# Three second-layer states by block turns and DRAM, the last layer one group later from group 11 on, and four reordered waits

### What does this kernel compute?

```python
def _gru_cell(inp, h, w_ih, w_hh, b_ih, b_hh):
    gi = inp @ w_ih.T + b_ih
    gh = h @ w_hh.T + b_hh
    i_r, i_z, i_n = jnp.split(gi, 3, axis=-1)
    h_r, h_z, h_n = jnp.split(gh, 3, axis=-1)
    r = jax.nn.sigmoid(i_r + h_r)
    z = jax.nn.sigmoid(i_z + h_z)
    n = jnp.tanh(i_n + r * h_n)
    return (1.0 - z) * n + z * h
...
A = (adj != 0).astype(x.dtype)
h = jnp.maximum(_layernorm(x, axis=-1), 0.0)
for i in range(3):
    m = jnp.einsum('bnd,de->bne', h, weight[i])
    aggr = jnp.einsum('bst,bsd->btd', A, m)
    h = _gru_cell(aggr, h, w_ih, w_hh, b_ih, b_hh)
return x + h
```

### Which lines change?

Three second-layer states, (2, 10) to (2, 12), move from the turned to the bounced states. From group 11 on the last layer's item stands one group further behind the first layer's. The flip of (1, 3) moves from step 8 to step 7. Flips of one step are sorted by bounce number. On VectorE, `nodes0_lo(3)` stands ahead of `mean_and_variance(4)` and of the next group's statistics; at the last item's step `new_state` stands ahead of `reset_part`; and at the last item `kept` and its sum with x are made in halves, one half of `kept` on GpSimd.

```diff
+LATE = 11
 ORDER = ([(1, 0), (1, 1), (1, 2), (2, 0), (1, 3), (2, 1), (3, 0)]
-         + [i for g in range(4, GROUPS) for i in ((1, g), (2, g - 2), (3, g - 3))]
-         + [(2, GROUPS - 2), (2, GROUPS - 1)] + [(3, g) for g in range(GROUPS - 3, GROUPS)])
+         + [i for g in range(4, LATE) for i in ((1, g), (2, g - 2), (3, g - 3))]
+         + [(1, LATE), (2, LATE - 2)]
+         + [i for g in range(LATE + 1, GROUPS) for i in ((1, g), (2, g - 2), (3, g - 4))]
+         + [(2, GROUPS - 2), (3, GROUPS - 4), (2, GROUPS - 1)] + [(3, g) for g in range(GROUPS - 3, GROUPS)])
...
-BOUNCED_STATES = [(1, g) for g in range(3, GROUPS - 1)]
+BOUNCED_STATES = [(1, g) for g in range(3, GROUPS - 1)] + [(2, g) for g in range(LATE - 1, LATE + 2)]
...
-        | {i: 8 if i == (1, 3) else AT[i] + 3 for i in BOUNCED_STATES})
+        | {i: AT[i] + 3 for i in BOUNCED_STATES})
...
             def step(m, back):
-                for what in at_step(FLIP, m - 1):
+                for what in sorted(at_step(FLIP, m - 1), key=BOUNCE_NO.get):
                     read_back(what)
...
-            def kept_part(it):
-                layer, g = it
-                n = AT[it]
+            def last_kept():
+                n = ITEMS - 1
+                g = GROUPS - 1
+                cols = half_of(1)
                 dve.wait_ge(s_z, n + 1)
-                dve.tensor_tensor(kept[:, n % 2, :], z_sb[:, n % 2, :], state[:, layer - 1, g % SLOTS, :],
-                                  ALU.mult).then_inc(s_kept, 1)
+                dve.tensor_tensor(kept[:, n % 2, cols], z_sb[:, n % 2, cols], state[:, LAYERS - 1, g % SLOTS, cols],
+                                  ALU.mult).then_inc(s_kept_last, 1)
+
+            def last_with_x(half):
+                n = ITEMS - 1
+                g = GROUPS - 1
+                cols = half_of(half)
+                if half == 1:
+                    dve.wait_ge(s_kept_last, 1)
+                else:
+                    dve.wait_ge(s_kept, n + 1)
+                dve.wait_ge(s_xt[g % SLOTS], (g // SLOTS + 1) * 16)
+                t = kept[:, n % 2, cols]
+                dve.scalar_tensor_tensor(out=t, in0=t, scalar=1.0 / H_SCALE, in1=x_turned[:, g % SLOTS, cols],
+                                         op0=ALU.mult, op1=ALU.add).then_inc(s_with_x, 1)
...
                 it, b1, b2, _ = back
-                if b2 is not None and it is not None and it != ORDER[-1]:
+                if b2 is not None and it is not None:
                     new_state(b2)
                 if b1 is not None:
                     reset_part(b1)
-                if b2 is not None and b2 != ORDER[-1] and (it is None or it == ORDER[-1]):
+                if b2 is not None and b2 != ORDER[-1] and it is None:
                     new_state(b2)
...
                     norm_moments(g)
+                    if NODES0_LO[3] == m:
+                        nodes0_lo(3)
                     if g in TURNED_FIRST:
                         mean_and_variance(g)
...
-                for g in at_step(NODES0_LO, m):
-                    if g == 3:
-                        nodes0_lo(g)
...
                 if b1 == ORDER[-1]:
-                    kept_part(b1)
-                if b1 is not None and b1[0] == LAYERS:
+                    last_kept()
+                    last_with_x(1)
+                    last_with_x(0)
+                elif b1 is not None and b1[0] == LAYERS:
                     with_x(b1)
...
+                cols = slice(0, N) if it != ORDER[-1] else half_of(0)
+                pool.tensor_tensor(kept[:, n % 2, cols], z_sb[:, n % 2, cols], state[:, layer - 1, g % SLOTS, cols],
                                    ALU.mult).then_inc(s_kept, 1)
```

More of the change, by code:

```diff
@@ L183, in build @@
             sem("s_bias"))
-        s_top = sem("s_top")
+        s_top, s_kept_last = sem("s_top"), sem("s_kept_last")
         s_prod, s_rows, s_wturn, s_whi, s_wlo = (
@@ L324, in step @@
                     store(back[2][1])
-                for what in at_step(FLIP, m):
+                for what in sorted(at_step(FLIP, m), key=BOUNCE_NO.get):
                     write_flipped(what)
@@ L790, in last_result @@
                 dve.wait_ge(s_fresh, n + 1 + half)
-                dve.wait_ge(s_with_x, g + 1)
+                dve.wait_ge(s_with_x, g + 2)
                 dve.wait_ge(s_store[g % SLOTS], g // SLOTS * 16)
@@ L961, in kept_part @@
                 wait_before(pool, s_state, n - 1)
-                pool.tensor_tensor(kept[:, n % 2, :], z_sb[:, n % 2, :], state[:, layer - 1, g % SLOTS, :],
+                cols = slice(0, N) if it != ORDER[-1] else half_of(0)
+                pool.tensor_tensor(kept[:, n % 2, cols], z_sb[:, n % 2, cols], state[:, layer - 1, g % SLOTS, cols],
                                    ALU.mult).then_inc(s_kept, 1)
@@ L972, in step @@
                 _, b1, b2, _ = back
-                if b1 is not None and b1 != ORDER[-1]:
+                if b1 is not None:
                     kept_part(b1)
```

### What did one profiled run look like?

The page is one execution under the profiler, slowest core; times in us unless marked ns, Lnnn a source line. Parts: engine busy times, 40 slices in busy tenths (PEclk is TensorE's granted clock), DMA queues, the critical chain, the costliest instruction groups (busy, mean ns, idle before and its releaser), DMA issues.

```text
span 243.1 us, 4700 instructions
## 1 busy us (share of the span) xinstructions
PE 230.7 (95%) x1479; PEld 120.4 (50%) x1479; DVE 203.0 (84%) x425; ACT 193.4 (80%) x327; POOL 159.7 (66%) x172
## 2 busy tenths in 40 slices
PE   7799989999979999999999999999999999999981
PEld 2444545554435545455455555454454555554530
DVE  2999999799969979797979989797969678585776
ACT  2698878999869888989899898889876786776752
POOL 1857768899865967686877958686748265344420
PEclk9999999999999999999999999999999999999997
DMA  6845340206968566584848485656365452701012
GB/s 221 322 151 163 107 129 4 88 10 179 228 132 145 161 100 179 102 200 100 182 111 175 130 159 146 94 148 104 96 114 144 101 117 43 131 3 43 3 44 86
DMA packets 74425, 29.75 MB, mean 122 GB/s; under 512 B 52640, under 2 KB 64800, under 8 KB 74400
## 3 DMA queue, kind: packets, MB, share of 16 engines
q1 hardware_dynamic: 74112, 28.85, 49.5%
q10 hardware_dynamic: 288, 0.59, 0.7%
HBM read 19.21 MB, written 10.22 MB: 121 GB/s over the span
## 4 chain that ended last, share of the span: by engine, by line
PE 73%; DVE 10%; DMA 6%; ACT 4%; issue 3%; SPq 2%; DVEq 0%; ACTq 0%
PE ps_r L347 7%; PE ps_z L356 7%; PE ps_z L347 7%; PE ps_z L353 7%; PE ps_r L353 7%; PE ps_r L356 7%; PE ps_n L347 4%; PE ps_n L450 4%; PE ps_n L448 4%; PE ps_n L353 4%; PE ps_n L449 4%; PE ps_n L356 4%; PE ps_u L396 3%; PE ps_u L397 3%; PE ps_turn L458 3%
## 5 line engine op out<-in xcount | busy, mean ns | idle before, releaser
L962 POOL TENSOR_TENSOR kept<-z_sb,state 128x512 f32<-128x512 f32 x47 | 59.8, 1273 | 55.8 <-ACT z_sb L557 48.1
L574 ACT ACTIVATE ps_n<-ps_n,w_hid_sb,back_scale 128x512 f32<-128x512 f32 x47 | 35.3, 751 | 32.4 <-PE ps_n L450 32.4
L752 DVE SCALAR_TENSOR_TENSOR ps_n<-z_sb,ps_n 128x512 f32<-128x512 f32 x47 | 32.3, 688 | 25.7 <-ACT ps_n L574 25.6
L968 POOL TENSOR_TENSOR parts<-state,parts 128x512 f16<-128x512 f32 x32 | 37.2, 1163 | 2.2 <-ACT parts L586 2.2
L557 ACT ACTIVATE z_sb<-ps_z,gate_bias,back_scale 128x512 f32<-128x512 f32 x48 | 37.3, 778 | 1.4 <-PE ps_z L356 1.4
L564 ACT ACTIVATE r_sb<-ps_r,gate_bias,back_scale 128x512 f32<-128x512 f32 x48 | 37.0, 771 | 0.2 <-PE ps_r L356 0.2
L745 DVE SCALAR_TENSOR_TENSOR ps_n<-ps_n,bhn_scaled,r_sb 128x512 f32<-128x512 f32 x48 | 36.0, 750 | 0.0
L738 DVE SCALAR_TENSOR_TENSOR u<-ps_u,u 128x512 f16<-128x512 f32 x48 | 32.6, 680 | 0.5 <-ACT u L580 0.4
L539 ACT ACTIVATE normed<-x_all,shift,inv_std 128x128 f32<-128x128 f32 x64 | 27.7, 500 | 5.4 <-POOL shift L940 5.4
L580 ACT ACTIVATE u<-ps_u 128x512 f16<-128x512 f32 x48 | 28.9, 602 | 3.6 <-PE ps_u L397 3.5
L396 PE MATMUL ps_u<-adj_one,nodes 128*128 128x128 f16 x192 | 26.6, 219 | 1.4 <-DMA nodes<-bounce 1.4
(11 more groups left out here) (112 smaller groups left out, 540.0 us busy)
## 6 DMA issues: line engine op xcount, KB each, us to landing
bounce<-flipped SPq DMA_DIRECT2D x92, 64.0 KB, 2.2
x_all<-in_x_n SPq DMA_DIRECT2D x16, 256.0 KB, 3.5
adj_int<-in_adj SPq DMA_DIRECT2D x16, 256.0 KB, 4.0
x_turned<-in_x_f SPq DMA_DIRECT2D x16, 256.0 KB, 3.4
out_h<-result SPq DMA_DIRECT2D x15, 256.0 KB, 2.8
nodes<-bounce SPq DMA_DIRECT2D x48, 64.0 KB, 3.2
parts<-bounce SPq DMA_DIRECT2D x11, 256.0 KB, 2.7
w_in_sb<-in_w_in ACTq DMA_DIRECT2D x1, 384.0 KB, 4.6
```

What stands on the lines that cost most here:

```text
L574: act.activation(to[:, cols], bank[:, cols], ACT.Tanh, bias=bias_ih[:, NN:NN + 1], scale=back_scale[:, NN:NN + 1]).then_inc(s_tanh, 1)
L962: pool.tensor_tensor(kept[:, n % 2, :], z_sb[:, n % 2, :], state[:, layer - 1, g % SLOTS, :], ALU.mult).then_inc(s_kept, 1)
L968: pool.tensor_tensor(part(layer, g, 1), state[:, layer, g % SLOTS, :], part(layer, g, 0), ALU.subtract).then_inc(s_lo, 1)
```

### How long did it take before?

| what | us |
|---|---|
| median of 3 runs | 246.27 (245.59 to 246.51) |
| the profiled execution | 244.89 |
| its span | 243.1 |
| TensorE busy | 230.7 (95%) |
| VectorE busy | 203.0 (84%) |
| ScalarE busy | 193.4 (80%) |
| GpSimd busy | 159.7 (66%) |

### What happened to the run time?

Change in run time: +3.0%.

| | before | after |
|---|---|---|
| median of 6 runs, us | 245.56 (244.66 to 246.51) | 252.87 (252.3 to 253.9) |
| the profiled execution, us | 244.89 | 253.90 |
| its span, us | 243.1 | 252.0 |

The changed kernel is slower: ratio 1.0304, 95% interval 1.0267 to 1.034, or 7.3 us by the medians.

A forecast was written before the change was run, and what follows sets the result against it. TensorE was taken as the bound from 70 to 231 us; savings of 1.35 + 1.2 + 0.25 + 0.65 + 0.2 = 3.65 us, less 0.8 us for SyncE's queue, gave 2.85 us net: 243.4 us, range 242.2 to 245.0 us.

The forecast's parts named there:

- the term for that queue: SyncE's queue, steps 31 to 40: state bounces of about 5.5 us make it lag 2 to 4 us; 0.8 us taken off.
- the strongest way to the other side: Queue lag makes TensorE wait for several second-layer states, doubled step-7 flip delays gates 1.2 us: 247.8 us; slower, chance 0.03.
- over 20% of idle time on VectorE: VectorE, where three 1.23 us transposes of the second-layer states are added: it has over 20% idle there.
- Three turns less on TensorE: Eight block transposes of each of three second-layer states leave TensorE's queue, 0.45 us a turn: 1.35 us saved.
- The wait for the nodes of (1, 3): TensorE's 1.4 us wait at 68.8 us should go, its flip moving a step ahead; counted as 1.2 us saved.
- TensorE's wait for L721: The 1.1 us wait shrinks little, as the copy behind the turn still queues on VectorE: 0.25 us saved.
- The last item's wait for the result before it: At item 47 the result passes L745, so TensorE starts about 0.65 us earlier.
- The tail in halves, one half of `kept` on GpSimd: In the tail, half of L776 goes to GpSimd and the two x additions are split: 0.2 us saved.

### Why was the prediction wrong?

The forecast was 243.4 us, 1.2% under the 246.27 us of the kernel before; measured were 252.87 us against 245.56 us before, 3.0% slower (interval 2.67% to 3.4%).

**The main cause** is SyncE's one in-order queue. From step 31 to 40 nine of ten steps bounce something through DRAM. A state's bounce holds the queue for its writes (1.9 to 2.5 us), for a standing wait until they have landed (1.3 to 1.8 us) and for its reads (2.4 to 3.4 us), with a store now and then 6.1 to 7.6 us, while a step of TensorE takes 4.33 us. The queue fell 7.9 us behind, and four aggregations waited 6.0 us in all for their nodes; items 39 to 44 took 29.23 us in place of 22.56. With the three states turned on TensorE again, and all else as changed, the kernel took 249.03 us: 3.8 us less by the medians, 4.9 us by the spans. With the bounces kept and only the writes issued ahead of the reads, so that the standing wait went, it took 248.86 us and the waits shrank to 2.3 us. The transfers were the same there, and the DMA engines' share from 182 to 202 us rose from 0.69 to 0.85, so the order of the queue, and not a limit of what the DMA engines can carry, held TensorE up. The loaded durations of writes and reads may still come from the transfers around them.

**The step that failed** is the term for that queue. The prediction named it, with the right sign, but sized a state's bounce at 5.5 us, the lag at 2 to 4 us and the price at 0.8 us. The 5.5 us came from one bounce on an otherwise idle queue; loaded, the writes took up to 2.5 us for 1.76, the reads up to 3.4 us for 2.36, and stores of x came on top. Over six consecutive bounces (write at 175.74 to write at 213.49) that is 37.8 us, or 6.8 us for each of the five states and 3.9 us for the one input group. At 5.5 us for each state and 3.5 us for the input group it would have been 31 us, and the flips that feed these bounces were ready over 30.6 us (175.1 to 205.7 us). So by an estimate from these rows the size of 5.5 us gives a lag of at most about 3 us, as the prediction had it, and the 5.0 us that the four bounces ahead of the write at 200.72 took beyond it made it 7.9 us. The prediction had also described, as the strongest way to the other side, TensorE waiting for several second-layer states in a row. That is what happened, but it was given a chance of 3% and 247.8 us.

**The second cause was not in the sum at all.** The new order moves the first layer's items of groups 12 to 15 one step ahead, and with them every table keyed to them. In item 25's step VectorE then has a flip, two statistics, the adjacency and the x addition, 6.65 us from one L749 to the next, where the same stretch took 4.65 us before, and items 23 to 32 take 42.7 us in place of 40.3. The order alone, with the three states turned, against the old order: 249.03 against 245.32 us, 3.7 us by the medians and 2.4 us by the spans. The prediction read over 20% of idle time on VectorE where the three added transposes go, and there TensorE indeed waited for no VectorE operation (170 to 225 us). But it did not ask what the order does from 115 to 160 us, where VectorE was busy 91% of the time already before. Most of the excess in item 25's step, 1.65 of 2.00 us, is the two operations stretched beside GpSimd, 0.39 to 1.07 us and 0.67 to 1.64 us.

**Three turns less on TensorE, forecast 1.35 us.** Right in mechanism and size where it can be read: items 36 and 39 start 4.33 us after the one ahead in place of 4.78. The third turn's share lies in the stretch that waited for the queue. It was simply outweighed.

**The wait for the nodes of (1, 3), forecast 1.2 us for its flip one step earlier.** Wrong in the profile. The wait of 1.4 us went, but the doubled bounce put 0.8 us of waiting for VectorE and 1.8 us for the parts of (0, 5) in its place, since their read stood behind eight writes and four other reads in the same queue; items 7 to 12 lost 1.3 us. The six kernels with the early flip took 25.27 to 26.47 us there in their profiles, and the two with the late one 24.52 and 24.64 us. With the order and the turned states as before and that flip alone moved back, the medians were 245.01 and 245.32 us, which doesn't separate them, so this cost is shown in the profiles and not in the time.

**TensorE's wait for L721, forecast 0.25 us for `nodes0_lo(3)` moved ahead.** It shrank from 1.1 to 0.6 us, and items 0 to 7 gained 0.33 us.

**The last item's wait for the result before it, forecast 0.65 us.** It shrank from 0.9 to 0.4 us: 0.5 us.

**The tail in halves, one half of `kept` on GpSimd, forecast 0.2 us.** The wrong way. From the start of the last `kept` on VectorE to the first `r_sb` there were 1.33 us before (237.86 to 239.19) and 1.55 us after (246.57 to 248.12). GpSimd took 0.96 us for its half, and the two halves of the x addition took 1.16 us beside it:

```profile
246.57 0.43 DVE L781 TENSOR_TENSOR kept<-z_sb,state 128x256 f32<-128x256 f32 x1
247.03 1.16 DVE L794 SCALAR_TENSOR_TENSOR kept<-kept,x_turned 128x256 f32<-128x256 f32 x2
248.12 0.41 DVE L801 SCALAR_TENSOR_TENSOR r_sb<-z_sb,r_sb 128x256 f32<-128x256 f32 x1
```

All that is left of the change without the three bounces and the order came to 245.32 us against 245.66: nothing that can be measured, where the prediction had over 2 us for it.

### What carries over to other kernels?

An in-order DMA queue is an engine of its own: add up, step by step, its issues and its standing waits, with loaded durations, before more work is put on it, and where the sum is longer than a step, the last consumer's slack must hold the whole lag that builds up. Issue a transfer that waits for nothing ahead of one that waits for an earlier transfer's landing. When an item moves in a schedule of tables, all that is keyed to it moves too, so look at each engine's fullest step and not at its mean.

### What did the runs show of the hardware?

- An issue's time on the queue goes with the pieces that it is cut into more than with its bytes: four writes of 64 KB took 1.76 us on an idle queue, and four reads of 64 KB in 64-byte pieces 2.36 us. Two reads of 128 KB in such pieces took 1.7 us, and 1.8 to 2.3 us on a loaded queue, while one read of 256 KB in whole rows took 0.34 us. The Trainium skill, "DMA: Bandwidth & Descriptors", section "Issuing engines are not separate DMA queues", says that a second issuing engine saves only the time to initiate the DMA, usually small beside the DMA itself. For a single instruction the trace agrees: 0.44 us for a write and 0.59 us for a read, beside medians of 2.2 and 3.2 us from issue to landing. But a state's bounce has eight of them, 4.1 us on an idle queue beside a step of 4.33 us, and that sum was not small; on ScalarE it came out of the gates, 257.41 us.
- A VectorE operation whose two inputs both lie in SBUF ran long beside a GpSimd operation on a 128x512 tile: the x addition (L820) took 0.68 us alone and 1.64 us beside two of these, while the operations of L756 and L772, with an input in PSUM, kept to 0.70 us. Over the run L820 averaged 0.98 us, where the same operation averaged 0.72 us before. The Trainium skill, "SBUF — State Buffer", section "Who interferes with whom", says that such an instruction contends with a GpSimd instruction that reads SBUF, through an exclusive lock on shared ports, and that the order of issue decides who blocks. At 138.47 the trace agrees: L820 began 0.25 us after a GpSimd operation that ran until 139.56, and ended 0.55 us after it. Beside GpSimd's power on a 128x4 tile it doesn't: that ran from 110.45 for 1.19 us, and L820 took its 0.68 us from 110.66, so by the measurement the size of GpSimd's operation matters too. No run kept GpSimd idle in item 25's step, so how much TensorE would have waited there for the added work alone stays open.
